# A tuned attention and convolution kernel: V, K, Q projections one slot earlier, softmax sums spread by one ones matmul

## The chip, the cores and the metric

The kernel runs on one core of a Trainium2 chip. Times are microseconds on the device. Before the change, three runs gave a median of 2272.13 us (2269.39 to 2275.32).

## The reference

Input x is 4 x 512 x 64 x 64, so each of four batches has 512 channels and N = 4096 positions. All is fp32.

```
q, k, v = wq x + bq, wk x + bk, wv x + bv          # 128 x 4096 each
attn    = softmax(q^T k, axis=-1)                  # 4096 x 4096 per batch
y       = wo (v attn^T) + bo + x                   # 512 x 4096
out     = gelu(y + blockdiag(wc) y)                # exact gelu, 4 blocks of 128 channels
```

## The kernel before

**Tiling.** A period g (32 of them: 4 batches of 8 chunks) handles 512 queries of one batch against all 4096 keys. Scores stand with keys on the partitions and queries in the columns. A period has 16 slots, p = 0 to 15 (`PAIRS`), each with 256 keys, that is two tiles of 128 x 512. The kernel is a software pipeline written out by hand in five in-order instruction streams (TensorE, ScalarE, VectorE, GpSimd, and SyncE, which issues the DMAs), with semaphores between them. There is no planner; the order of each stream is the order of its code.

**What one period does.** For slot p of period g:

- TensorE: `scores(p, g + 1)`, the scores of the *next* period, as six matmuls of split fp32r (hi and lo halves, L380 to L382), into bank pair p % 2 of `s_ps`. Then `values(p - 1, g)`, the product of V with the exponentials of the current period: two split products after an even slot; after an odd slot one split product and one full fp32 matmul (L418), whose exponentials `odd_nat` are not split.
- ScalarE: `exp_whole(p)`, the exponentials again in full precision into `p_ps` (L626), one of them per odd slot into `odd_nat` (L630); `save(p, g + 1)` copies the new scores to SBUF (L600); `exp_hi(p + 1)` makes the hi halves (L615, 1024 wide, before an even slot; L617, 512 wide, before an odd one). `exp_hi(p)` waits until `values(p - 2)` is over (`pv_done`).
- VectorE: `running_max(p - 1, g + 1)` (L848), then for each tile of slot p the lo half (L863, `rest_of_split`) and the running sum (L871). Two tiles in an even slot, one in an odd.
- GpSimd: subtracts the maximum from the saved scores (L768), starting when `max_all` is there, and sums the `odd_nat` tiles (L756, L752), three slots late (`NAT_LAG`). `odd_nat` of slot p waits for the native sum of slot p - 2.

**Projections.** For the first 24 periods (`project`) the kernel also projects V, K and Q of chunk n = g + 8. The slots are set by a table of constants (L187 to L195). TensorE: `project_v` in four slots from `V_AT` (L398), `project_k` and `project_q` in the slots of `K_AT` and `Q_AT`. ScalarE makes `xs_hi` from the loaded x in the same slots as V (L583); GpSimd makes `xs_lo` (L740) in four slots from `XS_AT`, behind the subtraction and ahead of the native sum of that slot. At `V_OUT_AT`, `K_OUT_AT` and `Q_OUT_AT` ScalarE copies the projection out of `w_ps` (L595 and L596, L587, L591) at the end of its slot, behind `exp_hi(p + 1)`; VectorE makes the lo half (L839, L828, L833) at the end of its slot, ahead of the next `running_max`; SyncE sends the result to DRAM. V, K, Q and the layer-2 output all use the one bank `w_ps`, so `layer2(0)`, at the head of slot 15, waits for `q_lo_done`. `Y_LOAD_AT` is the slot at which x is loaded again for the residual.

**End of a period.** TensorE: `layer2(0)`, `scores(15)`, then `layer2(1)` and `layer2(2)`, which write the banks `p_ps` and wait for `sums_done` of all tiles, then the transposes of the maximum, `layer2(3)`, the broadcast of the maximum (`max_broadcast`, L436), the sum stage and the last two `values`. ScalarE copies the broadcast maximum to `max_all` (L638); GpSimd's subtractions wait for that copy. In this text its start marks the beginning of a period.

**The sum stage.** The sums over keys are sums over partitions and must be spread to all partitions to normalise. Four matmuls with a column of ones (L447, `sum_columns`) give the sums with queries on the partitions, 128 x 4; VectorE takes their reciprocal (L887); four matmuls against the identity spread it (L436, `sum_broadcast`); ScalarE copies it from PSUM to `rsum_all` (L642); VectorE multiplies it with `pv_ps` (L894, `normalise`), which also waits for `values(15)`. TensorE's `values(0)` of the next period waits for that multiply, `scores(1)` for the copy.

Of the kernel before, what the change touches and what calls it, by code (L numbers as in the profile page):

```python
# [5 lines left out]
def attention_conv_kernel(nc: bass.Bass, x: bass.AP, wq: bass.AP, bq: bass.AP, wk: bass.AP,  # L6
# [10 lines left out]
    ALU = mybir.AluOpType  # L17
# [30 lines left out]
    with ctx:  # L48
# [15 lines left out]
        bo_c = sb("bo_c", [P, CT])  # L64
        y_bias = sb("y_bias", [P, CT])
        ident = sb("ident", [P, P])
        ones = sb("ones", [P, 1])

        s_sb = sb("s_sb", [P, PAIRS, 2, QC])
        w_nat = s_sb[:, PAIRS - 2:PAIRS, :, :].rearrange("p a b n -> p (a b) n")  # L70
# [27 lines left out]
        sum_sb = sb("sum_sb", [P, 2, QC])  # L98
        nat_sum = sb("nat_sum", [P, QC])
        warm = sb("warm", [P, 1])  # L100
        rsum_col = sb("rsum_col", [P, PT])
        rsum_all = sb("rsum_all", [P, QC])
        a_sb = sb("a_sb", [P, QC])
        a_hi = sb("a_hi", [P, QC], fp32r)
# [8 lines left out]
        w_ps = bank("w_ps", [P, QC])  # L113
        y_ps = [w_ps[:, :], p_ps[:, 0, :], p_ps[:, 1, :], w_ps[:, :]]
        y_last_ps = [s_ps[:, c % 2, c // 2, :] for c in range(CT)]
        sumc_ps = s_ps[:, 0, 0, 0:PT]
        maxt_ps = s_ps[:, 0, 1, :].rearrange("p (k j) -> p k j", k=PT)
        sumb_ps = s_ps[:, 1, 0, :]
        maxb_ps = s_ps[:, 1, 1, :]
# [52 lines left out]
        half_total = sem("half_total")  # L172
        pv_done = sem("pv_done")
        total_done = sem("total_done")
        sumc_ready = sem("sumc_ready")
        rcol_done = sem("rcol_done")
        sumb_ready = sem("sumb_ready")
        rsum_saved = sem("rsum_saved")
        a_done = sem("a_done")
        a_hi_done = sem("a_hi_done")  # L180
        a_lo_done = sem("a_lo_done")
# [2 lines left out]

        SETUP_STEPS = 3 + CT + 1
        LOADS2 = 2 + CT
        V_AT = 2  # L187
        V_OUT_AT = 6
        K_AT = {7: (0,), 8: (1, 2), 9: (3,)}
        K_OUT_AT = 10  # L190
        Q_AT = {11: (0,), 12: (1, 2), 13: (3,)}
        Q_OUT_AT = 14
        Y_LOAD_AT = 10
        A_AT = 3
        XS_AT = 5  # L195
        NAT_LAG = 3

        def tiles(p):
# [148 lines left out]
        def _(pe):  # L347
# [93 lines left out]
                pe.wait_ge(maxcol_done, m + 1)  # L441
                broadcast_column(maxb_ps, max_col).then_inc(maxb_ready, 1)

            def sum_columns(g):
                pe.wait_ge(total_done, g + 1)
                for k in range(PT):
                    mm = pe.matmul(sumc_ps[:, k:k + 1], sum_sb[:, 0, k * P:(k + 1) * P], ones[:, :],  # L447
                                   start=True, stop=True)
                mm.then_inc(sumc_ready, 1)

            def sum_broadcast(g):
                pe.wait_ge(rcol_done, g + 1)
                broadcast_column(sumb_ps, rsum_col).then_inc(sumb_ready, 1)

            def period(g, first=False, ahead=True, project=True, new_k=None, new_v=None):
                n = g + CHUNKS
                y = not first
                for p in range(PAIRS):
                    if p == LAST and y:
                        pe.wait_ge(xy_loaded[0], 16 * g)  # L460
                        pe.wait_ge(a_lo_done, g)
                        if project:
                            pe.wait_ge(q_lo_done, n + 1)
                        else:
                            pe.wait_ge(y_saved, START + CT * (g - 1))
                        layer2(0, g - 1, x_raw, y_ps[0])
                    if ahead:
                        if p == 0:
                            pe.wait_ge(q_loaded, 32 * (g + 1))
                        if p == 1:  # L470
                            if y:
                                pe.wait_ge(rsum_saved, g)
                            pe.wait_ge(maxb_saved, g + 1)
                        if p >= 2:
                            pe.wait_ge(max_done, PAIRS * (g + 1) + p - 1)
                        if new_k is not None and p % 2 == 0:
                            pe.wait_ge(k_loaded[p // 2], 32 * new_k)
                        scores(p, g + 1)
                    if 0 < p and (p < LAST or not ahead):
                        if p == 1 and y:  # L480
                            pe.wait_ge(a_done, g)
                        if new_v is not None and p % 2:
                            pe.wait_ge(v_loaded[p // 2], 48 * new_v)
                        values(p - 1, g)
                    if project and V_AT <= p < V_AT + PT:
                        if p == V_AT:
                            for c in range(CT):
                                pe.wait_ge(xk_loaded[c], 16 * (g + 1))
                            pe.wait_ge(q_lo_done, n)
                            if y:  # L490
                                pe.wait_ge(y_saved, START + CT * (g - 1))
                        project_v(p - V_AT, x_raw, w_ps)
                    if project and p in K_AT:
                        if K_AT[p][0] == 0:
                            pe.wait_ge(v_lo_done, n + 1)
                        for c in K_AT[p]:
                            project_k(c, n)
                    if project and p in Q_AT:
                        if Q_AT[p][0] == 0:
                            pe.wait_ge(k_lo_done, n + 1)  # L500
                        for c in Q_AT[p]:
                            project_q(c, n, w_ps[:, :])
                if not ahead:
                    values(LAST, g)
                if y:
                    pe.wait_ge(sums_done, TILES * (g + 1))
                    for c in (1, 2):
                        pe.wait_ge(xy_loaded[c], 16 * g)
                        layer2(c, g - 1, x_raw, y_ps[c])
                if ahead:  # L510
                    max_transpose(g + 1)
                if y:
                    pe.wait_ge(xy_loaded[3], 16 * g)
                    pe.wait_ge(y_saved, START + CT * (g - 1) + 1)
                    layer2(3, g - 1, x_raw, y_ps[3])
                if ahead:
                    max_broadcast(g + 1)
                sum_columns(g)
                if ahead:
                    if new_v is not None:  # L520
                        pe.wait_ge(v_loaded[CHUNKS - 1], 48 * new_v)
                    values(LAST - 1, g)
                sum_broadcast(g)
                if ahead:
                    values(LAST, g)

            for n in range(CHUNKS):
# [51 lines left out]
        def _(act):  # L579
# [22 lines left out]
            def exp_hi(p, g, first):  # L602
                if p == 0:
                    act.wait_ge(first_sub_done, g + 1)
                if not first or p >= 2:
                    act.wait_ge(pv_done, PAIRS * g + p - 1)
                if p == 0:
                    act.activation(even_hi[:, 0, :], s_sb[:, 0, 0, :], ACT.Exp)
                    if not first:
                        sum_copy(g - 1)  # L610
                act.wait_ge(sub_done, PAIRS * g + p + 1)
                if p == 0:
                    act.activation(even_hi[:, 1, :], s_sb[:, 0, 1, :], ACT.Exp)
                elif p % 2 == 0:
                    act.activation(even_hi[:, :, :], s_sb[:, p, :, :], ACT.Exp)  # L615
                else:
                    act.activation(odd_hi[:, :], s_sb[:, p, 0, :], ACT.Exp)  # L617
# [18 lines left out]
            def max_copy(m):  # L636
                act.wait_ge(maxb_ready, m + 1)
                act.activation(max_all[:, :], maxb_ps, ACT.Copy).then_inc(maxb_saved, 1)  # L638

            def sum_copy(g):  # L640
                act.wait_ge(sumb_ready, g + 1)
                act.activation(rsum_all[:, :], sumb_ps, ACT.Copy).then_inc(rsum_saved, 1)  # L642

            def split_a(g):
                act.wait_ge(a_done, g + 1)
# [2 lines left out]
            def period(g, first=False, ahead=True, project=True):  # L648
# [36 lines left out]
                        layer2(c, g - 1, x_raw, y_ps[c])  # L685
                if ahead:
                    max_copy(g + 1)
                    act.activation(warm[:, :], ones[:, :], ACT.Exp)

            act.wait_ge(b_loaded, 16 * 3)  # L690
            for n in range(CHUNKS):
# [30 lines left out]
            with act.Fori(G - CHUNKS, G - 1) as g:  # L722
                period(g, project=False)
            period(G - 1, ahead=False, project=False)
            sum_copy(G - 1)
            split_a(G - 1)
            for c in range(CT):
                layer2(c, G - 1, x_last, y_last_ps[c])
# [2 lines left out]
        def _(pool):  # L731
# [16 lines left out]
            def native_sum(p, g):  # L748
                k = p // 2
                pool.wait_ge(expn_done, CHUNKS * g + k + 1)  # L750
                if k == 0:
                    pool.tensor_tensor(nat_sum[:, :], odd_nat[:, :], ones[:, :].broadcast_to([P, QC]), ALU.mult)\  # L752
                        .then_inc(natsum_done, 1)
                else:
                    pool.wait_ge(natsum_done, CHUNKS * g + k)
                    pool.tensor_tensor(nat_sum[:, :], odd_nat[:, :], nat_sum[:, :], ALU.add)\  # L756
                        .then_inc(natsum_done, 1)
# [35 lines left out]
        def _(dve):  # L793
# [89 lines left out]
                   .then_inc(total_done, 1)  # L883

            def reciprocal(g):
                dve.wait_ge(sumc_ready, g + 1)
                dve.reciprocal(rsum_col[:, :], sumc_ps).then_inc(rcol_done, 1)  # L887

            def normalise(g, first):
                dve.wait_ge(rsum_saved, g + 1)  # L890
                dve.wait_ge(pv_done, PAIRS * (g + 1))
                if not first:
                    dve.wait_ge(a_lo_done, g)
                dve.tensor_tensor(a_sb[:, :], pv_ps[:, :], rsum_all[:, :], ALU.mult).then_inc(a_done, 1)  # L894
# [75 lines left out]
```

## Time and profile before

| | |
|---|---|
| median of 3 runs | 2272.13 us |
| profiled execution | 2270.83 us |
| its span | 2269.0 us |
| TensorE matmul busy | 2134.5 us, 94% |
| ScalarE busy | 1801.4 us, 79% |
| GpSimd busy | 1726.8 us, 76% |
| VectorE busy | 1718.1 us, 76% |
| mean granted TensorE clock | 0.989 |

The span is the stretch from the first to the last instruction of one execution; the execution's own time is 1.83 us longer. Between the starts of two copies to `max_all` lie 68.56 to 68.60 us in 18 of the 24 periods that project, and 59.16 to 59.23 us in the 7 that do not and have a successor. Busy times are sums of instruction times, and matmuls are pipelined, so a busy share of 94% is not the share of the peak.

### The profile page before, as it was taken

What the parts mean: (1) busy time and instruction counts of PE and PEld (TensorE: products, weight loads), DVE (VectorE), ACT (ScalarE), POOL (GpSimd) and SP (SyncE); (2) the same over time, 40 slices, a digit from 0 to 9 for tenths busy, and PEclk for the clock granted to TensorE, in tenths of its full rate; (3) what the DMA queues carried; (4) which work ended last, traced back from release to release, by engine and by line L of the source; (5) the groups of instructions that cost most, each with busy time, mean ns of one, the idle gap of its engine ahead of it and who ended that gap; (6) DMA issues with size and microseconds to landing.
All of it is one profiled execution on the core that took longest, in us unless ns stands there. A gap on an engine that the chain in (4) does not pass through costs nothing.

```text
span 2269.0 us, 32364 instructions
## 1 busy us (share of the span) xinstructions
PE 2134.5 (94%) x9260; PEld 1584.2 (70%) x9260; DVE 1718.1 (76%) x2354; ACT 1801.4 (79%) x2653; POOL 1726.8 (76%) x967
## 2 busy tenths in 40 slices
PE   7988999999999999999998999999999999999987
PEld 6867767777667777677776777776777666666653
DVE  3377778777778777778777787777787888888874
ACT  3477878878878878788877788788888888888885
POOL 3377777977778877779876688777788788888885
PEclk9998999999999999999999999999999999999999
DMA  4111221222442221211434212212233311111110
GB/s 172 56 55 57 73 91 46 81 82 92 137 131 72 83 82 65 92 67 60 135 109 135 90 48 82 82 65 91 77 116 120 102 47 47 46 46 46 46 56 37
DMA packets 109827, 182.41 MB, mean 80 GB/s; under 512 B 12624, under 2 KB 32080, under 8 KB 109776
## 3 DMA queue, kind: packets, MB, share of 16 engines
q1 hardware_dynamic: 109776, 181.72, 23.9%
q8 instruction: 34, 0.56, 0.1%
q14 instruction: 17, 0.14, 0.0%
HBM read 108.27 MB, written 73.40 MB: 80 GB/s over the span
## 4 chain that ended last, share of the span: by engine, by line
PE 46%; POOL 30%; issue 12%; ACT 7%; DVE 4%; ACTq 0%; POOLq 0%; DMA 0%; DVEq 0%; SPq 0%
POOL s_sb L768 19%; PE s_ps L380 5%; PE s_ps L381 5%; PE s_ps L382 5%; PE pv_ps L418 4%; POOL nat_sum L756 3%; POOL s_sb L765 3%; PE w_ps L382 3%; PE w_ps L380 3%; PE pv_ps L380 3%; PE w_ps L381 3%; PE pv_ps L381 3%; PE pv_ps L382 3%; PE p_ps L423 2%; PE w_ps L423 2%
## 5 line engine op out<-in xcount | busy, mean ns | idle before, releaser
L768 POOL TENSOR_TENSOR s_sb<-s_sb,max_all 128x1024 f32<-128x1024 f32 x480 | 1149.7, 2417 | 0.0
L848 DVE TENSOR_TENSOR max_sb<-s_ps,max_sb 128x1024 f32<-128x1024 f32 x480 | 585.0, 1219 | 133.4 <-ACT s_sb L600 128.0
L600 ACT ACTIVATE s_sb<-s_ps 128x1024 f32<-128x1024 f32 x512 | 525.7, 1027 | 196.1 <-PE s_ps L382 151.7
L380 PE MATMUL s_ps<-q_hi,k_lo 128*128 128x512 f32 x1024 | 473.2, 462 | 21.5 <-DVE max_sb L845 8.0
L871 DVE TENSOR_TENSOR sum_sb<-p_ps,sum_sb 128x512 f32<-128x512 f32 x704 | 479.5, 681 | 0.0
L626 ACT ACTIVATE p_ps<-s_sb 128x512 f32<-128x512 f32 x768 | 436.2, 592 | 1.8 <-DVE sum_sb L871 1.6
L756 POOL TENSOR_TENSOR nat_sum<-odd_nat,nat_sum 128x512 f32<-128x512 f32 x224 | 294.2, 1313 | 164.8 <-ACT odd_nat L630 164.8
L863 DVE TENSOR_TENSOR even_lo<-p_ps,even_hi 128x512 fp32r<-128x512 f32 x512 | 350.9, 685 | 88.8 <-ACT p_ps L626 87.0
L381 PE MATMUL s_ps<-q_lo,k_hi 128*128 128x512 f32 x1024 | 405.1, 396 | 0.0
L382 PE MATMUL s_ps<-q_hi,k_hi 128*128 128x512 f32 x1024 | 404.9, 395 | 0.0
L765 POOL TENSOR_TENSOR s_sb<-s_sb,max_all 128x512 f32<-128x512 f32 x64 | 80.7, 1282 | 286.2 <-ACT max_all L638 286.2
L380 PEld LDWEIGHTS s_ps<-q_hi,k_lo 128*128 128x128 f32 x1024 | 194.4, 190 | 128.5 <-DVE max_sb L848 50.3
L418 PE MATMUL pv_ps<-odd_nat,v_nat 128*128 128x512 f32 x512 | 262.5, 594 | 3.4 <-ACT odd_nat L630 3.4
L615 ACT ACTIVATE even_hi<-s_sb 128x1024 fp32r<-128x1024 f32 x224 | 235.7, 1052 | 11.0 <-PE pv_ps L382 10.8
L381 PEld LDWEIGHTS s_ps<-q_lo,k_hi 128*128 128x128 f32 x1024 | 194.6, 190 | 59.8 <-issue 28.8
L630 ACT ACTIVATE odd_nat<-s_sb 128x512 f32<-128x512 f32 x256 | 160.3, 626 | 91.3 <-POOL nat_sum L756 78.5
L382 PEld LDWEIGHTS s_ps<-q_hi,k_hi 128*128 128x128 f32 x1024 | 193.9, 189 | 43.9
L380 PE MATMUL pv_ps<-even_hi,v_lo 128*128 128x512 f32 x512 | 206.6, 404 | 10.2 <-DVE even_lo L863 10.2
L381 PE MATMUL pv_ps<-even_lo,v_hi 128*128 128x512 f32 x512 | 200.8, 392 | 0.0
L382 PE MATMUL pv_ps<-even_hi,v_hi 128*128 128x512 f32 x512 | 200.6, 392 | 0.0
L863 DVE TENSOR_TENSOR odd_lo<-p_ps,odd_hi 128x512 fp32r<-128x512 f32 x256 | 174.4, 681 | 0.3 <-ACT p_ps L626 0.3
L617 ACT ACTIVATE odd_hi<-s_sb 128x512 fp32r<-128x512 f32 x256 | 160.1, 625 | 12.9 <-PE pv_ps L418 10.7
(124 smaller groups left out, 3216.4 us busy)
## 6 DMA issues: line engine op xcount, KB each, us to landing
x_raw<-in_x_dram SPq DMA_DIRECT2D x220, 256.0 KB, 3.7
out_dram<-x_raw SPq DMA_DIRECT2D x124, 256.0 KB, 3.5
s_sb<-in_x_dram SPq DMA_DIRECT2D x9, 1024.0 KB, 8.0
q_hi_scratch<-stage_hi SPq DMA_DIRECT2D x31, 256.0 KB, 2.0
q_lo_scratch<-stage_lo SPq DMA_DIRECT2D x31, 256.0 KB, 2.3
q_hi<-q_hi_scratch SPq DMA_DIRECT2D x31, 256.0 KB, 3.2
q_lo<-q_lo_scratch SPq DMA_DIRECT2D x31, 256.0 KB, 3.5
k_hi_scratch<-stage_hi SPq DMA_DIRECT2D x24, 256.0 KB, 2.0
```

Of the source, the lines that this page charges most:

```text
L380: pe.matmul(o, a_lo, b_hi, start=start, stop=False)
L381: pe.matmul(o, a_hi, b_lo, start=False, stop=False)
L382: return pe.matmul(o, a_hi, b_hi, start=False, stop=stop)
L418: mm = pe.matmul(pv_ps[:, :], v_nat[:, p // 2, :], odd_nat[:, :], start=False, stop=(p == LAST))
L600: act.activation(s_sb[:, p, :, :], s_ps[:, p % 2, :, :], ACT.Copy).then_inc(s_saved, 1)
L615: act.activation(even_hi[:, :, :], s_sb[:, p, :, :], ACT.Exp)
L626: act.activation(p_ps[:, i % 2, :], s_sb[:, p, h, :], ACT.Exp).then_inc(exps_done, 1)
L756: pool.tensor_tensor(nat_sum[:, :], odd_nat[:, :], nat_sum[:, :], ALU.add)\
L768: pool.tensor_tensor(s_sb[:, p, :, :], s_sb[:, p, :, :], max_all[:, None, :].broadcast_to([P, 2, QC]), ALU.subtract)\
L848: dve.tensor_tensor(max_sb[:, :, :], s_ps[:, p % 2, :, :], max_sb[:, :, :], ALU.max)\
L863: dve.tensor_tensor(lo, p_ps[:, i % 2, :], hi.bitcast(fp32), ALU.subtract)\
L871: dve.tensor_tensor(sum_sb[:, i % 2, :], p_ps[:, i % 2, :], sum_sb[:, i % 2, :], ALU.add).then_inc(sums_done, 1)
```

## The change

It moves every projection step one slot ahead: V from slots 2 to 5 to slots 1 to 4, K from 7 to 9 to 6 to 8, Q from 11 to 13 to 10 to 12, their outlets from 6, 10, 14 to 5, 9, 13, the second x load from 10 to 9, and `xs_lo` on GpSimd from slots 5 to 8 to slots 4 to 7. In the sum stage one fp32 matmul with a 128 x 128 matrix of ones gives the sums on all partitions at once, and VectorE takes the reciprocal of that 128 x 512 tile straight from PSUM into `rsum_all`. The 128 x 4 reciprocal, the identity matmuls behind it and ScalarE's copy go.

```diff
-        ones = sb("ones", [P, 1])
+        ones = sb("ones", [P, P])
...
-        V_AT = 2
-        V_OUT_AT = 6
-        K_AT = {7: (0,), 8: (1, 2), 9: (3,)}
-        K_OUT_AT = 10
-        Q_AT = {11: (0,), 12: (1, 2), 13: (3,)}
-        Q_OUT_AT = 14
-        Y_LOAD_AT = 10
+        V_AT = 1
+        V_OUT_AT = 5
+        K_AT = {6: (0,), 7: (1, 2), 8: (3,)}
+        K_OUT_AT = 9
+        Q_AT = {10: (0,), 11: (1, 2), 12: (3,)}
+        Q_OUT_AT = 13
+        Y_LOAD_AT = 9
         A_AT = 3
-        XS_AT = 5
+        XS_AT = 4
...
-            def sum_columns(g):
+            def sum_broadcast(g):
                 pe.wait_ge(total_done, g + 1)
-                for k in range(PT):
-                    mm = pe.matmul(sumc_ps[:, k:k + 1], sum_sb[:, 0, k * P:(k + 1) * P], ones[:, :],
-                                   start=True, stop=True)
-                mm.then_inc(sumc_ready, 1)
-
-            def sum_broadcast(g):
-                pe.wait_ge(rcol_done, g + 1)
-                broadcast_column(sumb_ps, rsum_col).then_inc(sumb_ready, 1)
+                pe.matmul(sumb_ps, ones[:, :], sum_sb[:, 0, :], start=True, stop=True)\
+                  .then_inc(sumb_ready, 1)
...
                         if p == 1:
                             if y:
-                                pe.wait_ge(rsum_saved, g)
+                                pe.wait_ge(rsum_done, g)
...
-                sum_columns(g)
+                sum_broadcast(g)
                 if ahead:
                     if new_v is not None:
                         pe.wait_ge(v_loaded[CHUNKS - 1], 48 * new_v)
                     values(LAST - 1, g)
-                sum_broadcast(g)
-                if ahead:
                     values(LAST, g)
...
                 if p == 0:
                     act.activation(even_hi[:, 0, :], s_sb[:, 0, 0, :], ACT.Exp)
-                    if not first:
-                        sum_copy(g - 1)
...
-            def sum_copy(g):
-                act.wait_ge(sumb_ready, g + 1)
-                act.activation(rsum_all[:, :], sumb_ps, ACT.Copy).then_inc(rsum_saved, 1)
...
             def reciprocal(g):
-                dve.wait_ge(sumc_ready, g + 1)
-                dve.reciprocal(rsum_col[:, :], sumc_ps).then_inc(rcol_done, 1)
+                dve.wait_ge(sumb_ready, g + 1)
+                dve.reciprocal(rsum_all[:, :], sumb_ps).then_inc(rsum_done, 1)
 
             def normalise(g, first):
-                dve.wait_ge(rsum_saved, g + 1)
+                dve.wait_ge(rsum_done, g + 1)
```

## Rows read from the trace of the kernel before

**Rows 1.** Windows, two periods. Columns: stretch, its length, busy us of each engine, clock.
```profile
743.56:812.12 68.56, 65.39 (x290) 48.85 (x289) 53.44 (x73) 56.22 (x83) 53.91 (x30) 1.00 0.23 76
...
1839.88:1899.08 59.20, 56.98 (x234) 40.81 (x233) 51.29 (x70) 52.35 (x76) 48.96 (x26) 1.00 0.13 44
```

**Rows 2.** Waits: engine and line that waited, for whom, total us, times, longest.
```profile
PE w_ps L423 <- DVE stage_lo L833: 51.8, 23, 2.3
```

**Rows 3.** Chain of waits, 743 to 812: start us, us, what.
```profile
743.56 0.60 ACT max_all L638
...
757.42 0.70 POOL nat_sum L752
...
764.39 0.56 POOL xs_lo L740
...
765.59 1.31 POOL nat_sum L756
766.92 0.64 ACT odd_nat L630
...
773.94 1.22 DVE max_sb L848
775.21 0.50 PE s_ps L380
...
786.15 0.23 PE s_ps L380
...
805.81 0.86 PE p_ps L423 x2
```

**Rows 4.** Timeline, 743 to 750: start us, us, engine, line, instruction, [idle before, releaser].
```profile
743.36 0.95 PE L447 MATMUL s_ps<-ones,sum_sb 128*128 128x1 f32 x8
...
744.17 0.48 PE L380 MATMUL pv_ps<-even_hi,v_lo 128*128 128x512 f32 x1
...
745.65 1.06 PE L436 MATMUL s_ps<-ident,rsum_col 128*128 128x128 f32 x8
...
746.46 0.47 PE L380 MATMUL pv_ps<-odd_hi,v_lo 128*128 128x512 f32 x1
...
748.35 0.69 DVE L894 TENSOR_TENSOR a_sb<-pv_ps,rsum_all 128x512 f32<-128x512 f32 x1 [3.83 <-PE pv_ps L418]
```

**Rows 5.** Groups by line and form: count, busy us, mean ns of one, idle before.
```profile
L887 DVE RECIPROCAL rsum_col<-s_ps 128x4 f32<-128x4 f32 x32 | 5.9, 183 | 73.7 <-PE s_ps L447 73.7
...
L798 DVE COPY wvT<-w_ps 128x512 f32<-128x512 f32 x1 | 0.7, 691 | 1.2 <-PE w_ps L354 1.2
...
L819 DVE COPY y_bias<-pv_ps 128x4 f32<-128x4 f32 x1 | 0.2, 163 | 1.3 <-PE pv_ps L375 1.3
```

**Rows 6.** DMA issues of x: page (median us to landing), and timeline at 743.
```profile
x_raw<-in_x_dram SPq DMA_DIRECT2D x220, 256.0 KB, 3.7
...
743.69 3.42 SPq L265 DMA_DIRECT2D x_raw<-in_x_dram  x4
```

**Rows 7.** Timeline, 770 to 776, VectorE at V's outlet.
```profile
773.47 0.56 DVE L839 TENSOR_TENSOR stage_lo<-w_ps,stage_hi 128x384 fp32r<-128x384 f32 x1 [0.31 <-ACT stage_nat L596]
```

**Rows 8.** Timeline, 1853 to 1856, ScalarE in slot 3 of a non-projecting period (M = 1839.88).
```profile
1854.82 0.63 ACT L630 ACTIVATE odd_nat<-s_sb 128x512 f32<-128x512 f32 x1 [0.48 <-POOL nat_sum L752]
```

**Rows 9.** Timeline, 794 to 806, ScalarE and VectorE at Q's outlet.
```profile
796.88 1.06 ACT L615 ACTIVATE even_hi<-s_sb 128x1024 fp32r<-128x1024 f32 x1 [0.41 <-PE pv_ps L382]
...
801.03 0.67 ACT L591 ACTIVATE stage_hi<-w_ps,bq_c 128x512 fp32r<-128x512 f32 x1
...
801.73 0.75 DVE L833 SCALAR_TENSOR_TENSOR stage_lo<-w_ps,bq_c,stage_hi 128x512 fp32r<-128x512 f32 x1 [0.79 <-ACT stage_hi L591]
...
802.40 1.22 DVE L848 TENSOR_TENSOR max_sb<-s_ps,max_sb 128x1024 f32<-128x1024 f32 x1
...
803.53 0.68 DVE L863 TENSOR_TENSOR odd_lo<-p_ps,odd_hi 128x512 fp32r<-128x512 f32 x1
...
804.12 0.68 DVE L871 TENSOR_TENSOR sum_sb<-p_ps,sum_sb 128x512 f32<-128x512 f32 x1
```

More of the change, by code:

```diff
@@ L100, in attention_conv_kernel @@
         warm = sb("warm", [P, 1])
-        rsum_col = sb("rsum_col", [P, PT])
         rsum_all = sb("rsum_all", [P, QC])
@@ L115, in attention_conv_kernel @@
         y_last_ps = [s_ps[:, c % 2, c // 2, :] for c in range(CT)]
-        sumc_ps = s_ps[:, 0, 0, 0:PT]
         maxt_ps = s_ps[:, 0, 1, :].rearrange("p (k j) -> p k j", k=PT)
@@ L174, in attention_conv_kernel @@
         total_done = sem("total_done")
-        sumc_ready = sem("sumc_ready")
-        rcol_done = sem("rcol_done")
         sumb_ready = sem("sumb_ready")
-        rsum_saved = sem("rsum_saved")
+        rsum_done = sem("rsum_done")
         a_done = sem("a_done")
@@ L687, in period @@
                     max_copy(g + 1)
-                    act.activation(warm[:, :], ones[:, :], ACT.Exp)
+                    act.activation(warm[:, :], ones[:, 0:1], ACT.Exp)
             act.wait_ge(b_loaded, 16 * 3)
@@ L724, in _ @@
             period(G - 1, ahead=False, project=False)
-            sum_copy(G - 1)
             split_a(G - 1)
@@ L751, in native_sum @@
                 if k == 0:
-                    pool.tensor_tensor(nat_sum[:, :], odd_nat[:, :], ones[:, :].broadcast_to([P, QC]), ALU.mult)\
+                    pool.tensor_tensor(nat_sum[:, :], odd_nat[:, :], ones[:, 0:1].broadcast_to([P, QC]), ALU.mult)\
                         .then_inc(natsum_done, 1)
```

## The prediction

> **What bounds the kernel now.** The windows come first. A period that projects takes 68.56 us and holds 65.39 us of TensorE busy time; one that does not takes 59.20 with 56.98 [rows 1]. TensorE is nearly full, so the question is what sits in the rest. The waits give the largest gap that repeats: TensorE waits before layer2(0) for the low half of Q (L833), 23 times, 51.8 us, 2.25 each [rows 2]. The new slots aim at that gap.
>
> The chain of waits over one projecting period says what a gap is worth. M is the start of the copy of the broadcast maximum (743.56), and offsets count from it. From M the chain is on GpSimd: subtractions, the native sum of slot 1 (nat(1), +13.9), xs_lo, the native sum of slot 3 (nat(3), +22.0 to +23.3). At +23.4 ScalarE, which has been waiting, runs odd_nat of slot 5; over ScalarE and VectorE it comes to a maximum at +30.4, and TensorE takes it from +31.65 (775.21) up to the Q stall [rows 3]. Three things are to be seen: the order of GpSimd's work sets the first third; the sum stage (L447, L887, L436, L642, L894) is nowhere in it; and behind the Q stall it is TensorE to the next M.
>
> **The sum stage.** Removed from TensorE: the column matmuls, 743.36 to 744.17 = 0.81 us, and the broadcast, 745.65 to 746.46 = 0.81 [rows 4]. Added: one 128x512 fp32 matmul, 0.86 by L423, which has that form and its two passes in the chain [rows 3]. Net -0.76 us of TensorE per period, and ScalarE loses a 0.6 us copy. Values(15) then ends 0.76 earlier, and the normalising multiply, which today starts at +4.79 after 3.83 us of waiting for it [rows 4], could start at +4.03.
>
> A 128x512 reciprocal does not occur. From below it costs what a VectorE copy of that shape costs, 0.69; from above, if all 183 ns of the 128x4 form went by column, 23.4 us. A copy of 4 columns took 163 ns and one of 512 took 691, so 1.04 ns a column and 159 fixed; the reciprocal of 4 took 183, so 24/4 = 6 ns a column [rows 5]. I take 512 x 6 + 159 = 3.2 us, nearer the low end because four columns cost so little. It starts near +0.8 and ends near +4.0, inside the present wait for values(15). ScalarE has 1.4 us of slack in slot 3 (below), so up to about 4.6 us it is hidden; beyond, it holds VectorE.
>
> The Trainium skill (VectorE: DVE Perf Modes, "First, the fixed hardware budget") states that reciprocal is an iterative divide with a repeat count of 8, and under "Specifications" a clock of 0.96 GHz. Taken as 8 cycles a column this is an estimated 4.3 us, where the trace's slope says 3.2. By that figure the sum below would grow by 1 us, in the last period alone.
>
> The 0.76 us bring nothing inside a period. GpSimd starts from M whatever follows M, and ScalarE meets it soon: in the periods without projection odd_nat(3) waits 0.48 us for nat(1), until +14.94 [rows 8]. A ScalarE that comes 0.76 earlier waits 1.24 there. Those periods stay at 59.2.
>
> **The slots, first half.** The x loads are issued from +0.1 to +3.5 and land 3.7 later [rows 6], by about +7.2. V(0) is wanted after values(0), near +7.9: no wait. At two batch starts the loads come some 5 us later; TensorE stalls there but meets the chain below again, an estimated 0.4 us each.
>
> GpSimd's xs_lo tiles move up one slot, 1.2 to 1.3 us each (764.39 to 765.59 [rows 3]). Today none stands before nat(1) and two before nat(3); in the new order one and three. So nat(1) ends at +16.1 instead of +14.9 and nat(3) at +24.6 instead of +23.3; from nat(5) on the counts are equal. ScalarE would be ready for odd_nat(3) at +14.7 (today's 14.9, less 0.76, plus one xs_hi copy of 0.52) and waits 1.4 us; odd_nat(5) moves from +23.4 to +24.6.
>
> The V copies now follow in slot 5, close behind odd_nat(5): save, the 1024-wide exponential, the copies, with v_lo on VectorE at +28.0 (today +29.9 in slot 6) and, queued behind it, the maximum of slot 5 at +28.45 to +29.7. TensorE's scores(7) wait for that maximum and start at +29.7 with K(0) done. Today scores(8) wait in the same way, for the maximum at 773.94 behind v_lo, and start at +31.65 [rows 3, 7]. A slot of scores and even values is twelve matmuls of 0.23 [rows 3], 2.8 us, so today's TensorE is at the same point of its work at +28.85. **The new kernel is 0.9 us behind**: it had dropped 0.76 us of work, and GpSimd's 1.25 came through all the same.
>
> Today TensorE needs 22.1 us from scores(8) to the end of Q(3) at +53.7 (three matmuls after the values(12) that L615 waits for at 796.88 [rows 9]). The new one has slot 7's 2.8 before them and 0.25 before scores(11), whose maximum is queued behind k_lo in slot 9: 29.7 + 25.1 = +54.8 for the end of values(12), all projections done. It is 1.1 behind.
>
> **The tail.** The three outlets move from even to odd slots, Q's to slot 13. There ScalarE waits 0.25 for values(12), runs the 1024-wide exponential of slot 14 (0.95; today a 512-wide one, 0.54), then the Q copy, and VectorE's q_lo starts 0.70 behind that copy (801.03, 801.73 [rows 9]): at 54.8 + 0.25 + 0.95 + 0.70 = +56.7, over by +57.4. TensorE comes to layer2(0) at +57.7 (scores, six matmuls of 0.23, and odd values, three and 0.86, after +54.8). The 2.25 us stall is gone.
>
> What is late next is VectorE, which works in order. Behind q_lo stand max(13), four tile steps of slot 14, max(14) and two of slot 15: 2 x 1.13 + 6 x 0.60 = 5.86 us (802.40 to 803.53, 803.53 to 804.12 [rows 9]). Today q_lo stands in slot 14 with one maximum and two tile steps behind it. So the last sum ends at about +63.3. Layer2(1) writes a bank that this sum reads; TensorE, through with layer2(0) and scores(15) at +60.7, waits 2.5 us for it. Today layer2(1) starts at 805.7 = +62.1 [rows 3], and the next M is 6.4 us on [rows 1]. So the next M is at 63.3 + 6.4 = +69.7 against +68.56.
>
> **The sum.** +1.15 us in each of the 24 projecting periods = +27.6; 0 in the 7 others. In the last period the reciprocal lies bare: +3.0 against -0.8 for matmuls and -1.0 for copy and hand-overs, +1.2. Together +28.8 us. The profiled execution took 2270.83 us (span 2269.0), so 2299.6; it stands 1.3 under the median of 2272.13, by which it is 2301. I say 2300.
>
> **Rivals.**
> 1. The Q stall goes and nothing takes its place: 23 x 2.25 = 52 less, 2220; with GpSimd's 1.05 paid, 23 x 1.2 = 28 less, 2245. For it: TensorE is the fullest engine, and this is its largest gap. Against it: VectorE has 5.86 us behind q_lo, and TensorE needs 3.0 to reach the same bank. Chance 0.10, at 2245. The Trainium skill (Perfetto Trace Analysis, "Optimization Strategy") advises just this step: find the gaps of the busiest engine and make what they wait for start sooner.
> 2. A wash: ScalarE and GpSimd slip less than I think, and the tail only trades 2.25 for 2.5. Within 0.3%, about 7 us, which is what a measurement of this kernel can tell from no change: 2272. Chance 0.08.
> 3. The reciprocal is long. Past 4.6 us it holds VectorE, then the tiles of slots 0 to 3, and every further us costs 31: at 8 us 2300 + 105 = 2405. Against it: 6 ns a column [rows 5]. Chance 0.05.
> 4. As forecast but larger: each odd outlet holds VectorE and then TensorE some 0.3 us more than I count, 24 x 0.9 = 22, 2322. Chance 0.05.
>
> The forecast has 0.72. Slower by over 0.3% is 0.72 + 0.05 + 0.05 less 0.02 for the forecast's own lower edge, 0.80; within it 0.08 + 0.02 = 0.10; faster 0.10. The range goes from 2262 to 2314: rivals 1, 3 and most of 4 stay outside, 0.2 together; rival 2 lies in it.
>
> **What would show it.** Right: 24 periods near 69.7 and 7 at 59.2; L423 no longer waits for L833; layer2(1) waits about 2.5 us for the running sum (L871) in the projecting periods too; nat(1) and nat(3) 1.25 later after M, ScalarE waiting at both; v_lo near +28; a reciprocal near 3.2 us that nobody waits for but in the last period. Wrong: VectorE's last sum before +61 and projecting periods under 68; other periods away from 59.2; the multiply held by the reciprocal past +5.

## The result and the profile after the change

The changed kernel takes 2333.99 us (median of 4 runs, 2333.19 to 2336.2), the kernel before 2271.66 (4 runs beside it). The ratio is 1.0274, with a 95% interval of 1.0257 to 1.0292: 62 us slower, where 28 were forecast. The profiled execution took 2333.85 us with a span of 2332.1. From here on +x is again an offset from M, the start of the copy of the broadcast maximum.

The page of the changed kernel: busy time of each engine with its share of the span, then groups of instructions as in [rows 5].

```profile
PE 2134.2 (92%) x8812; PEld 1560.9 (67%) x8812; DVE 1804.4 (77%) x2354; ACT 1800.2 (77%) x2621; POOL 1726.2 (74%) x967
...
L868 DVE RECIPROCAL rsum_all<-s_ps 128x512 f32<-128x512 f32 x32 | 107.4, 3357 | 87.7 <-PE s_ps L442 87.7
```

TensorE has 448 matmul passes fewer (14 in each of 32 periods) and is busy for as long as before: something made its other matmuls longer. VectorE gained the reciprocal, 3.36 us each.

Windows of the changed kernel, columns as in [rows 1]. The first is the period that most projecting ones look like (median of the 24: 71.37), then comes the one at full clock, then one without projection. Below them stand stretches of 3 us in the first, from +27.0 to +39.0.

```profile
839.96:911.36 71.40, 65.92 (x275) 48.68 (x274) 56.05 (x73) 56.42 (x82) 53.96 (x30) 0.98 0.22 73
1415.61:1485.43 69.82, 64.36 (x275) 47.52 (x274) 55.85 (x73) 56.29 (x83) 53.94 (x30) 1.00 0.22 74
...
1902.24:1961.44 59.20, 56.35 (x220) 39.29 (x220) 54.34 (x70) 51.91 (x75) 48.95 (x26) 1.00 0.14 47
...
866.96:869.96 3.00, 1.21 (x4) 0.74 (x5) 2.00 (x3) 2.89 (x7) 3.00 (x2) 0.98 0.18 68
869.96:872.96 3.00, 3.00 (x8) 2.33 (x8) 3.00 (x5) 2.16 (x5) 3.00 (x3) 0.50 0.81 269
872.96:875.96 3.00, 3.00 (x14) 2.42 (x13) 2.54 (x4) 2.19 (x4) 3.00 (x2) 0.95 0.48 165
875.96:878.96 3.00, 3.00 (x13) 2.10 (x13) 2.94 (x5) 1.78 (x4) 3.00 (x3) 1.00 0.00 0
```

Read the third column from the end, the granted clock. TensorE is busy 1.21 of 3 us, and in the next 3 us the clock is 0.50, 1.2 GHz instead of 2.4, with 8 matmuls where the following stretches hold 13 or 14. The two periods hold the same 275 matmuls and differ by 1.58 us in length and by 1.56 in TensorE's busy time.

The timeline of TensorE in the same place, columns as in [rows 4], shows the wait and the matmuls behind it.

```profile
868.66 0.49 PE L376 MATMUL w_ps<-xs_hi,wT_lo 128*128 128x512 f32 x1 [1.88 <-DVE stage_lo L820]
...
870.22 0.63 PE L377 MATMUL s_ps<-q_lo,k_hi 128*128 128x512 f32 x1
870.65 0.63 PE L378 MATMUL s_ps<-q_hi,k_hi 128*128 128x512 f32 x1
...
873.69 0.40 PE L377 MATMUL pv_ps<-even_lo,v_hi 128*128 128x512 f32 x1
873.92 0.39 PE L378 MATMUL pv_ps<-even_hi,v_hi 128*128 128x512 f32 x1
```

K(0) waits 1.88 us for v_lo; behind it matmuls start every 0.43 us, from 873.46 on every 0.23 again. The nine from 869.71 on take 3.75 us instead of about 2.1.

Waits of the whole execution, columns as in [rows 2].

```profile
PE p_ps L419 <- DVE sum_sb L852: 66.9, 30, 2.6
PE w_ps L376 <- DVE stage_lo L820: 40.3, 22, 1.9
...
PE w_ps L394 <- DMA x_raw<-in_x_dram: 8.1, 2, 4.4
```

The wait of [rows 2] is gone. TensorE now waits for the last running sum (2.6 us in each projecting period, 1.0 in the others). It also waits for v_lo ahead of K(0), the first projection matmuls of K, where the kernel before waited 0.58 at most. It has two waits for x, at the two batch starts.

Where the 63 us of span between the two traces are: the 24 projecting intervals sum to 1716.1 us against 1656.5 (+59.6), the 7 others to 414.3 against 414.4, the start up to the first M takes 127.33 against 124.22 (+3.1, with nothing of the change in it but a larger memset of ones), the last period 74.36 against 73.97 (+0.4).

### The profile page after: what moved, and what is told of

The parts are those of the page before. It is cut to its first block, busy times and chain, and to the rows that moved or that the text cites. A ratio compares the mean times of both kernels' runs of the same rounds, so it can differ in the third digit from the quotient of the medians.

```text
span 2332.1 us, 31458 instructions
## 1 busy us (share of the span) xinstructions
PE 2134.2 (92%) x8812; PEld 1560.9 (67%) x8812; DVE 1804.4 (77%) x2354; ACT 1800.2 (77%) x2621; POOL 1726.2 (74%) x967
## 4 chain that ended last, share of the span: by engine, by line
PE 41%; POOL 28%; issue 15%; DVE 8%; ACT 5%; DMA 1%; DVEq 0%; ACTq 0%; SPq 0%; POOLq 0%
POOL s_sb L749 18%; PE s_ps L376 5%; DVE max_sb L829 4%; PE s_ps L377 4%; PE s_ps L378 4%; POOL nat_sum L737 3%; POOL s_sb L746 3%; PE pv_ps L376 3%; PE pv_ps L377 3%; PE pv_ps L378 3%; PE p_ps L419 3%; PE pv_ps L414 2%; PE w_ps L376 2%; PE w_ps L377 2%; PE w_ps L378 2%
## 5 line engine op out<-in xcount | busy, mean ns | idle before, releaser
L376 PE MATMUL s_ps<-q_hi,k_lo 128*128 128x512 f32 x1024 | 458.5, 448 | 34.6 <-DVE max_sb L829 24.6
L377 PE MATMUL s_ps<-q_lo,k_hi 128*128 128x512 f32 x1024 | 411.4, 402 | 0.0
L378 PE MATMUL s_ps<-q_hi,k_hi 128*128 128x512 f32 x1024 | 410.7, 401 | 0.0
L844 DVE TENSOR_TENSOR even_lo<-p_ps,even_hi 128x512 fp32r<-128x512 f32 x512 | 349.6, 683 | 65.1 <-ACT p_ps L612 63.5
L376 PE MATMUL pv_ps<-even_hi,v_lo 128*128 128x512 f32 x512 | 221.4, 432 | 11.5 <-DVE even_lo L844 11.5
```

What stands on the lines that cost most here:

```text
L376: pe.matmul(o, a_lo, b_hi, start=start, stop=False)
L377: pe.matmul(o, a_hi, b_lo, start=False, stop=False)
L378: return pe.matmul(o, a_hi, b_hi, start=False, stop=stop)
L844: dve.tensor_tensor(lo, p_ps[:, i % 2, :], hi.bitcast(fp32), ALU.subtract)\
```

## The experiments

In all of them "period" is a projecting one at full clock, and "lengthened" counts those over 1 us longer than it, of the 21 that are neither first in the kernel nor at a batch start. The kernel before has 68.57 and 4 lengthened, the changed one 69.82 and 20. Each run left one trace, so these counts are of one execution each.

**sum_only.** The changed kernel with the slots of before.

```
-        V_AT = 1
-        V_OUT_AT = 5
...
+        V_AT = 2
+        V_OUT_AT = 6
...
```

> Slots as before, sum stage as changed. My theory: GpSimd starts from M and ScalarE meets it in slot 3, so 0.76 us less TensorE work and a 3.36 us reciprocal inside VectorE's wait give nothing in a period: projecting periods 68.6, others 59.2, only the last period 1 to 2 us longer, 2273 in all. Rival A, the reciprocal holds VectorE: every period longer, by 0.2 us or more, 2280 and up. Rival B, TensorE's own work bounds the period: 0.76 x 31 less, 2249.

Measured: 2267.35 us, ratio 0.9976 [0.9966, 0.9986]. The period is 68.59, 5 lengthened; a wait of scores(2) grew from 0.26 to 0.65 us, and the Q stall stands at 2.25. The sum stage neither costs nor brings anything in a period. Where the 5.6 us of gain against 2273.0 lie is not shown: the two profiled executions differ by 2.1 us only. In them the batch start that took 73.93 us before took 68.60 here, and other stretches grew.

**slots_only.** The kernel before with the new constants alone.

> Slots as changed, sum stage as before. The after trace has 69.8 us periods where TensorE's granted clock stays full and 71.4 where it falls to 0.5 behind the wait for v_lo at +28.7. Theory of order (GpSimd's xs_lo ahead of the native sums, then VectorE behind q_lo): at least 69.8 in each projecting period, 2300. Theory of the clock on top: the fall follows TensorE's idle time near +23 to +29; here TensorE has 0.76 us more work before it, so the gap is near 1.9 us in place of 2.6. If the clock stays up 2300, if it still falls 2333. Rival, the sum stage is what made it slower: 2272.

Measured: 2334.75 us, 1.0272 [1.0252, 1.0292]: the whole loss. Period 69.80, 19 lengthened, K(0) waiting 1.87 to 1.90 in most periods and layer2(1) 2.57. A lengthened period of it, and its TensorE behind K(0), where matmuls come to start 0.42 us apart:

```profile
481.07:552.48 71.41, 66.73 (x290) 50.11 (x289) 52.97 (x73) 56.89 (x84) 53.95 (x30) 0.98 0.22 73
...
509.76 0.50 PE L380 MATMUL w_ps<-xs_hi,wT_lo 128*128 128x512 f32 x1 [1.90 <-DVE stage_lo L839]
...
511.46 0.63 PE L382 MATMUL s_ps<-q_hi,k_hi 128*128 128x512 f32 x1
511.88 0.63 PE L380 MATMUL s_ps<-q_hi,k_lo 128*128 128x512 f32 x1
```

Here the 0.76 us wait that the changed kernel has at +23.6 is absent, and the clock falls all the same.

**zero_matmuls.** To tell the clock from the waits: the changed kernel, with TensorE kept busy ahead of the wait for v_lo by 8 matmuls with zero weights that add nothing to `pv_ps`. (A tile of zeros, written once at the start, is not shown.)

```
                         if K_AT[p][0] == 0:
+                            for _ in range(8):
+                                pe.matmul(pv_ps[:, :], zeros[:, :].broadcast_to([P, P]), q_hi[:, :], start=False, stop=False)
                             pe.wait_ge(v_lo_done, n + 1)
```

> The changed kernel with eight more fp32r matmuls on TensorE ahead of the wait for v_lo, 8 x 0.23 = 1.8 us inside the 2.1 us in which it stands still there; they add a product with zero weights to pv_ps, so the result does not change. If the granted clock, fallen to 0.5 for some 3.4 us behind this wait, is the 1.5 us per period that my sum lacked: no fall, projecting periods of 69.8, 2300. If it is something else in that place (a DMA, a queue): 71.4 or longer, 2334 or more.

Measured: 2334.54 us, 1.0258 [1.0233, 1.0283]. TensorE in a period with M = 841.31:

```profile
867.56 2.42 PE L487 MATMUL pv_ps<-q_hi,zeros 128*128 128x512 f32 x8
870.04 0.50 PE L377 MATMUL w_ps<-xs_hi,wT_lo 128*128 128x512 f32 x1
...
904.88 1.43 PE L420 MATMUL p_ps<-x_raw,M_sb 128*128 128x512 f32 x2 [2.58 <-DVE sum_sb L856]
905.44 1.29 PE L377 MATMUL p_ps<-a_hi,woM_lo 128*128 128x512 f32 x1
906.53 0.63 PE L378 MATMUL p_ps<-a_lo,woM_hi 128*128 128x512 f32 x1
```

I had expected 2300 and missed. The matmuls behind K(0) start every 0.23 us now and layer2(1) starts at +63.5 as in the period at full clock; there the clock falls behind the other wait, of 2.58 us, and the period is 71.45 all the same, in 20 of 21. The fall moved; it did not go.

**zero_both.** The same (the 8 now stream `wT_hi` in place of `q_hi`), with 10 more ahead of the wait for the sums.

```
+                    if project:
+                        add_nothing(10)
                     pe.wait_ge(sums_done, TILES * (g + 1))
```

> The run before filled TensorE's wait before K(0); the clock did not fall there any more, but behind the next one, the 2.6 us before layer2(1) at +63.5, and the period stayed at 71.45. Here ten more products with zero weights, 2.3 us, fill that one too. If the 1.6 us of a period that I did not foresee is the clock, which falls behind one of the two waits and moves to the other when one is filled: 69.8 in the projecting periods, granted clock 1.00, 2300. If the added matmuls themselves cost that time, or something else sits there: 71.4 or more, 2334 or more.

Measured: 2297.38 us, 1.0109 [1.0092, 1.0126]. One window of it, and TensorE ahead of layer2(1):

```profile
826.11:895.89 69.78, 68.52 (x293) 50.92 (x292) 55.85 (x73) 56.32 (x82) 54.01 (x30) 1.00 0.23 74
```

```profile
886.86 2.48 PE L448 MATMUL pv_ps<-wT_hi,zeros 128*128 128x512 f32 x10
889.59 1.13 PE L420 MATMUL p_ps<-x_raw,M_sb 128*128 128x512 f32 x2 [0.25 <-DVE sum_sb L862]
```

None of the 21 periods is lengthened. 18 matmuls more per period, and the kernel is 36.6 us faster than the changed one (2333.99 - 2297.38). That is the price of the fallen clock in the changed kernel. What is left, 2297, is near the forecast of 2300, and that is in part luck. Between the traces the 21 comparable periods take 17.3 us more than before, less than 21 x 1.15 = 24.2 because the fallen periods of the kernel before are gone too (8.3 us). The start, the first interval, the two batch starts and the last period, which the forecast put at 1.2, add 8.7.

**q_outlet_13.** Rival 1 by itself: the kernel before, with only Q copied out one slot earlier, its four projection steps put into slots 11 and 12.

```
-        Q_AT = {11: (0,), 12: (1, 2), 13: (3,)}
-        Q_OUT_AT = 14
+        Q_AT = {11: (0, 1), 12: (2, 3)}
+        Q_OUT_AT = 13
```

> The kernel before with only Q's outlet moved from slot 14 to 13 (Q projected in slots 11 and 12). This takes the 2.25 us stall of layer2(0) away and nothing of the first half changes. Theory: VectorE, with a maximum and four tile steps more behind q_lo, takes its place; layer2(1) waits 2.5 us for the last sum, period 68.7 to 68.8: 2276, more if the clock falls behind that wait. Rival, the stall was worth its length: 66.4, 2220.

Measured: 2283.9 us, 1.005 [1.0033, 1.0067]. One window of it, and TensorE at layer2(1) of that period:

```profile
1096.35:1164.91 68.56, 65.09 (x290) 49.02 (x289) 53.25 (x73) 56.50 (x83) 53.94 (x30) 1.00 0.40 129
```

```profile
1158.60 1.13 PE L423 MATMUL p_ps<-x_raw,M_sb 128*128 128x512 f32 x2 [2.57 <-DVE sum_sb L871]
```

The largest gap of the fullest engine is gone, a wait of 2.57 us for the sums stands in its place, and the period is what it was, 68.56. By the traces, what made the kernel slower is that 10 of 21 periods are lengthened instead of 4.

**nat_first.** The changed kernel, with GpSimd's native sum ahead of xs_lo in its slot.

```
-                    if project and XS_AT <= p < XS_AT + CT:
-                        split_x(p - XS_AT, n, x_raw)
                     if p > NAT_LAG and (p - NAT_LAG) % 2:
...
                         native_sum(p - NAT_LAG, g)
+                    if project and XS_AT <= p < XS_AT + CT:
+                        split_x(p - XS_AT, n, x_raw)
```

> The changed kernel with GpSimd's native sum put ahead of xs_lo in the same slot; no work added or removed. If xs_lo ahead of nat(1) and nat(3) is what delays the first half: nat(3) ends at +23.4 in place of +24.6, v_lo at +26.8 in place of +28.0, TensorE's wait before K(0) falls from 1.9 to about 0.8 us, the clock stays full, and the period is 68.5: 2274. The tail stays bound by VectorE's last sum, 2.6 us of wait for layer2(1). If the GpSimd order does not matter: 2334.

Measured: 2289.83 us, 1.0086 [1.0062, 1.0109]. Period 68.57, that is 1.25 less: one xs_lo on GpSimd's chain. The total was expected at 2274 and missed: 11 of 21 periods are lengthened, and the clock did not stay full. The wait of K(0), expected near 0.8, is 1.75: v_lo is 1.2 us sooner, but the 0.76 us wait ahead of it, at +23.6, went too, so TensorE also comes sooner.

**before_nat_first.** The same edit in the kernel before.

> The kernel before with the native sum ahead of xs_lo on GpSimd alone. nat(3) ends at +22.1 in place of +23.3, v_lo 1.2 earlier; TensorE's waits before K(0) and scores(8), together 0.8 to 1.0 us, go, and it is then bound by its own work to the Q stall: period 67.6 to 67.8 in place of 68.57: 2250. If the order on GpSimd only matters in the changed slots: 2272.

Measured: 2269.96 us, 0.9982 [0.9972, 0.9992], where 2250 was expected. Period 68.44, where 67.7 was expected, 3 lengthened. The wait at K(0) went, one of 0.5 us for k_lo came at +44.6, and the Q stall is 2.25 as before: a first half that is sooner is given back to the next outlet.

**max_first.** The changed kernel, with VectorE's lo halves of V, K and Q behind the running maximum of their slot instead of ahead of it.

```
                     if p and ahead:
                         running_max(p - 1, g + 1)
+                    if project and p - 1 == V_OUT_AT:
+                        new_values(n, w_ps, stage_hi[:, 0:SPLIT * P], stage_lo[:, 0:SPLIT * P])
+                    if project and p - 1 == K_OUT_AT:
+                        keys(n, stage_hi[:, :], stage_lo[:, :])
...
                     for i, h in tiles(p):
```

> The changed kernel with VectorE's lo halves of V, K, Q put behind the running maximum of their slot instead of ahead of it. By my reading VectorE stands idle for ScalarE's copy at each outlet (3.3, 2.1 to 2.7 and 2.1 us) while that maximum is ready. Then scores(7) no longer wait behind v_lo, and behind q_lo stand 4.7 us in place of 5.9: period 1.5 shorter, 68.3 with a full clock, 69.8 if it still falls once a period: 2264 to 2298. If VectorE's order at the outlets does not bound the tail: 2334.

Measured: 2258.82 us, 0.9932 [0.991, 0.9955]. Period 67.82, 2.0 less, 5 lengthened, although K(0) waits 1.88 us as in the changed kernel; the wait for the sums is 1.48.

**both_orders.** Both of these edits on the changed kernel.

> The changed kernel with both reorderings, the native sum ahead of xs_lo on GpSimd and the running maximum ahead of the lo halves on VectorE. If the two delays are separate and add up: 1.2 + 1.5 us less than 69.8, 67.1 with a full clock, 68.6 if it falls once a period: 2237 to 2273, so for the first time not slower than the kernel before. If one of them only hides the other: 68.3 or more, 2265 to 2300.

Measured: 2230.5 us, 0.9812 [0.9795, 0.9828]: faster than both kernels. One window, and its two waits of TensorE:

```profile
864.56:931.57 67.01, 63.84 (x275) 47.69 (x274) 56.30 (x73) 55.82 (x83) 53.91 (x30) 1.00 0.24 76
```

```profile
892.00 0.49 PE L376 MATMUL w_ps<-xs_hi,wT_lo 128*128 128x512 f32 x1 [1.72 <-DVE stage_lo L820]
...
892.78 0.40 PE L376 MATMUL s_ps<-q_hi,k_lo 128*128 128x512 f32 x1
...
925.28 1.12 PE L419 MATMUL p_ps<-x_raw,M_sb 128*128 128x512 f32 x2 [1.45 <-DVE sum_sb L852]
```

Period 67.01 and none lengthened, with two waits left that are each under 1.8 us. Scores(7) start 0.78 us behind the start of K(0), with no wait, since the maximum that they need no longer stands behind v_lo; in the changed kernel they start 1.05 us behind it (1444.29 and 1445.34 in the period at M = 1415.61), right after that maximum.

**old_slots_orders.** The same two orders and the new sum stage, in the slots of before: do the new slots bring anything at all?

> Slots as before, the new sum stage, both reorderings (native sum ahead of xs_lo, running maximum ahead of the lo halves). TensorE's waits of the first half go and its 0.76 us less work count for once; the Q stall of 2.25 stays, or grows by 0.3, since q_lo now stands behind max(14): period 66.8 to 67.3, 2230 to 2242. If this equals the changed slots with both reorderings (2230), the slots as such bring nothing.

Measured: 2285.29 us, 1.0057 [1.004, 1.0074]. Missed (2230 to 2242 expected): period 69.05, 8 lengthened, with waits of 0.7 for v_lo, 0.9 for k_lo and 2.50 for q_lo. In the same order of work the new slots are worth 2.0 us a period. With the orders of the old code they cost 1.25.

**xs_later** is both_orders with xs_lo one slot later (`XS_AT = 5`), **xs_later_old_sum** that with the sum stage of before.

> Changed slots and sum, both reorderings, and xs_lo on GpSimd back in slots 5 to 8. Then only one xs_lo stands before nat(3), which ends at +22.1; the wait before K(0), 1.7 us at +27.4 with xs_lo in slots 4 to 7, should fall to 0.5 and all behind it come 1.2 earlier: period 65.8 in place of 67.0, 2201. If K(1), K(2) or K(3) then wait for xs_lo, or VectorE alone bounds the tail: 66.5 to 67, 2218 to 2230.

> The same with the sum stage of before. It tells whether the new sum stage is worth anything once the rest does not hide it. If GpSimd and VectorE still bound the period: no difference, 65.8, 2201. If TensorE's work bounds it: 0.76 more in each of 31 periods at most, up to 2225.

Measured: 2229.24 us, 0.9809 [0.9793, 0.9826], and 2234.04, 0.9827 [0.9811, 0.9844]. Periods 67.03 and 67.08. The wait of K(0) shrank from 1.72 to 0.46, a wait of 1.23 for k_lo came at +41.9, and the period did not move: 65.8 was missed, and the other branch of the expectation came. The two runs differ by 5 us with intervals that overlap. The sum stage is worth 0.05 us a period; most of the difference between the two traces lies in the second period (2.1 us) and the first batch start (3.2), and no run shows that it comes from the sum stage.

## Why the prediction was wrong

**The step that failed.** The sum, 24 x 1.15, takes matmuls at one rate. It has no term for TensorE's granted clock, that is, it put the price of slower matmuls at nothing without a reason, and the clock is the other half of the loss. The forecast of the period was 69.7; the one period in which the clock held took 69.82. In 20 of 21 it did not hold, and they are on average 1.7 us longer: most had one fall behind K(0), two had one behind the wait for the sums instead, and three, of 72.8 us, had both. In the two traces the 21 periods differ by 52.2 us: 21 x 1.25 = 26.3 are the delay that was forecast, and 26 the clock (34.3 in the changed kernel, less 8.3 in the kernel before). zero_both prices it in one comparison: 36.6 us; its 24 intervals sum to 1678.6 us, 22.1 more than before, where the step said 27.6 (the trace before had lengthened periods of its own, a batch start of 73.93 among them).

The sign of it was in the trace before. A window of a period with M = 399.26, behind its Q stall:

```profile
399.26:469.28 70.02, 66.87 (x290) 50.04 (x289) 53.44 (x73) 56.24 (x84) 53.95 (x30) 0.98 0.22 74
460.00:463.00 3.00, 3.00 (x8) 2.35 (x8) 0.54 (x1) 0.00 (x0) 0.00 (x0) 0.50 0.15 57
```

The prediction leaned on the periods of 68.56 to 68.60 and passed over three of 70.0 to 70.2. They said that a wait of 2.25 us is sometimes followed by 1.2 GHz, and the change was about to make two such waits out of one. One fall of 1.6 us in each of 24 periods is 38 us, which belonged into the range at its upper end; the changed kernel shows that a period can even take two.

**The missing half of a forecast wait.** The prediction placed scores(7) in time, "with K(0) done", but did not ask how long TensorE stands idle ahead of K(0). V(3) is done earlier by a slot, v_lo only by 1.9 us (+28.0 against +29.9), since the V copies stand behind odd_nat(5) on ScalarE, and that waits for GpSimd. So the 0.58 us of before, which the profile puts down to xs_lo, became 1.88, for v_lo alone. The length of the period does not feel this (zero_matmuls fills the wait, and layer2(1) starts at the same +63.5); the clock does. The wait in the kernel before:

```profile
774.16 0.50 PE L380 MATMUL w_ps<-xs_hi,wT_lo 128*128 128x512 f32 x1 [0.58 <-POOL xs_lo L740]
```

**Point by point, the rest held.** The timeline of the period at full clock (M = 1415.61) has the offsets of the forecast:

```profile
1430.69 1.06 POOL L733 TENSOR_TENSOR nat_sum<-odd_nat,ones 128x512 f32<-128x512 f32 x1
...
1438.91 1.30 POOL L737 TENSOR_TENSOR nat_sum<-odd_nat,nat_sum 128x512 f32<-128x512 f32 x1
...
1440.24 0.63 ACT L616 ACTIVATE odd_nat<-s_sb 128x512 f32<-128x512 f32 x1 [1.54 <-POOL nat_sum L737]
```

```profile
1443.60 0.56 DVE L820 TENSOR_TENSOR stage_lo<-w_ps,stage_hi 128x384 fp32r<-128x384 f32 x1 [3.24 <-ACT stage_nat L584]
...
1445.34 0.50 PE L376 MATMUL s_ps<-q_hi,k_lo 128*128 128x512 f32 x1
```

```profile
1472.48 0.75 DVE L814 SCALAR_TENSOR_TENSOR stage_lo<-w_ps,bq_c,stage_hi 128x512 fp32r<-128x512 f32 x1 [2.09 <-ACT stage_hi L579]
...
1478.40 0.68 DVE L852 TENSOR_TENSOR sum_sb<-p_ps,sum_sb 128x512 f32<-128x512 f32 x1
```

```profile
1479.13 1.13 PE L419 MATMUL p_ps<-x_raw,M_sb 128*128 128x512 f32 x2 [2.60 <-DVE sum_sb L852]
```

- GpSimd: nat(1) ends at +16.1 (1430.69 + 1.06 - 1415.61) and nat(3) at +24.6, both as forecast, and ScalarE's odd_nat(5) starts at +24.6. nat_first confirms the price: 1.25 us a period back when one xs_lo leaves the chain.
- V's outlet: v_lo +28.0, scores(7) +29.7, both as forecast [rows 7 has the v_lo of before].
- Q's outlet and VectorE's queue: q_lo at +56.9 (forecast 56.7), the last sum at +62.8 to +63.5 (forecast an end at 63.3), layer2(1) at +63.5 behind a wait of 2.6 (forecast 2.5), layer2(0) without a wait. The eight pieces of work behind q_lo (two maxima and six tile steps), put at 5.86 us from [rows 9], take 5.85 (1473.15 to 1479.00). The prediction gives [rows 3] for the +62.1 at which layer2(1) started before; that row has 805.81, which is +62.25, and the timeline 805.65, which is +62.1. q_outlet_13 shows the same exchange without the rest of the change.
- The periods without projection: 59.2, unchanged, although VectorE is busy for 3.0 us more in each [rows 1].
- The batch starts: V(0) waits 3.6 and 4.4 us for x, and these periods take 72.76 and 74.87. The prediction had 0.4 us for each and did not put even that into the sum. The trace before has 68.56 and 73.93 there, so +5.1 in all, with the clock in it (mean 0.95 and 0.93 in these two, 1.00 and 0.95 before).
- The start: +3.1 us that no step foresaw and no experiment explains. The start lasts 124.4 to 127.2 us in the traces of the experiments, with no order that follows their edits; the 127.2 is slots_only, which has not the larger memset.
- The last period: +0.4 us in the traces, where the sum had +1.2.

**The reciprocal.** Forecast 3.2 us, measured 3.36. No period but the last is longer for it:

```profile
1416.47 3.36 DVE L868 RECIPROCAL rsum_all<-s_ps 128x512 f32<-128x512 f32 x1 [2.61 <-PE s_ps L442]
1419.86 0.69 DVE L875 TENSOR_TENSOR a_sb<-pv_ps,rsum_all 128x512 f32<-128x512 f32 x1
...
2314.65 3.36 DVE L868 RECIPROCAL rsum_all<-s_ps 128x512 f32<-128x512 f32 x1 [5.38 <-PE s_ps L442]
```

The normalising multiply starts at +4.25 right behind it, where +4.03 was hoped for: it now waits for the reciprocal, no longer for values(15), and sum_only shows that the period does not feel that. With 159 ns fixed [rows 5] it is 6.25 ns a column. The Trainium skill (VectorE: DVE Perf Modes, "First, the fixed hardware budget") with its repeat count of 8 had given the prediction an estimate of 4.3 us for this; the measurement decides, 3.36.

**The rivals.** Rival 1 is shown to be wrong by q_outlet_13, for the reason given against it. The Trainium skill (Perfetto Trace Analysis, "Optimization Strategy") says to find the gaps of the engine one optimises for and to make what they wait for start sooner or end faster; in q_outlet_13 starting it sooner brought 0.5% more time. Rival 3 did not come: sum_only is no slower. Rival 4 came nearest with its number, 2322, but had the wrong cause: VectorE was held no longer at the outlets than counted. Rival 2 did not come.

**What stays open.** What decides whether the clock falls behind a given wait. Waits of 2.57 to 2.6 us for the sums were followed by it in 10 of 21 periods in q_outlet_13, and in nearly all of zero_matmuls; K(0)'s 1.88 in nearly all of the changed kernel, but in max_first, with the same 0.76 and 1.88 us at +23.6 and +28.7, only 5 periods were lengthened. A period of max_first at full clock, and its K(0):

```profile
737.94:805.80 67.86, 63.75 (x275) 47.67 (x274) 56.40 (x73) 55.98 (x83) 54.03 (x30) 1.00 0.24 79
...
766.65 0.49 PE L376 MATMUL w_ps<-xs_hi,wT_lo 128*128 128x512 f32 x1 [1.88 <-DVE stage_lo L820]
```

Slots_only falls in 19 of 21 without the 0.76. So neither the length of the wait nor that pair of waits settles it, and these runs leave it open. By the same token part of the gain of max_first and both_orders over the changed kernel is falls that did not come, and why they did not is as open.

## What to carry to other kernels

Where a step is moved, work out not only when the waiting instruction starts but how long its engine stands still ahead of it, and look in the trace of before for periods that are longer than the rest with a granted clock under 1: they price what a new wait on TensorE can cost on top of itself. A wait for an engine that works in order is not removed by bringing one producer forward if other work stands behind that producer in its own queue. Here the order within the slot (the maximum ahead of the outlet, the native sum ahead of xs_lo) was worth 2.8 us a period in the new slots, and cost 0.5 in the old ones; the slots were worth something only with it. Judge such constants together with the order of the code around them, since each alone can be a loss.

## What the hardware showed that was not expected

- TensorE's clock falls to 0.50 (1.2 of 2.4 GHz) for some 3 to 4 us behind some single waits of 1.9 to 2.6 us in a kernel whose TensorE is busy 92% of the time, and a fall costs about 1.6 us (71.40 against 69.82). Filling one wait moves the fall to the next; filling both with matmuls of zero weight made the kernel 36.6 us faster. The Trainium skill (TensorE: Matmul & The Clock Gate, "A second HAM failure mode: psum-queue depth-cycling") tells of a kernel whose TensorE idles for short times between groups of matmuls, so that the clock goes to and fro between its two levels; the windows above agree with that (1.21 of 3 us busy, then 0.50, then 1.00 again).
- A reciprocal of 128x512 fp32 from PSUM takes 3.36 us on VectorE, five times a copy of that shape [rows 5], and 32 of them varied by 2 ns.
